# An attention block with group norm: the first tiles reordered, and the last products taken as channels by queries

**Trace summary.** How to read it: one execution, slowest core, us unless ns; L and a number is a source line. 1 busy time by engine, 2 the same in 40 slices (tenths; PEclk the granted TensorE clock), 3 DMA queues, 4 the chain that set the end, 5 groups by cost and what they waited for, 6 DMA issues and landing times.

```text
span 125.5 us, 3198 instructions
## 1 busy us (share of the span) xinstructions
PE 114.0 (91%) x1193; PEld 79.2 (63%) x1193; DVE 96.1 (77%) x240; ACT 90.8 (72%) x126; POOL 87.4 (70%) x73
## 2 busy tenths in 40 slices
PE   5987976869999999999999999999999999998981
PEld 2442544547767777666656776776567867776970
DVE  3688799999776967988669579775695887776832
ACT  3039499499987878777897878878878788788200
POOL 2054079489999998999759988998666666766000
PEclk9999999999999999999999999999999999999999
DMA  4594007968889998999999999999999999999602
GB/s 112 140 341 161 0 4 133 174 116 166 167 60 205 194 179 145 239 193 190 132 261 195 140 202 235 193 139 213 214 173 124 208 230 196 123 209 227 168 5 84
DMA packets 67728, 20.66 MB, mean 165 GB/s; under 512 B 65409, under 2 KB 66177, under 8 KB 67713
## 3 DMA queue, kind: packets, MB, share of 16 engines
q1 hardware_dynamic: 67280, 20.46, 87.2%
q10 hardware_dynamic: 432, 0.00, 0.2%
HBM read 2.36 MB, written 2.10 MB: 36 GB/s over the span
## 4 chain that ended last, share of the span: by engine, by line
PE 71%; DVE 10%; POOL 6%; issue 4%; DMA 4%; ACT 3%; POOLq 0%; DVEq 0%
PE scores L743 10%; PE o_ps L761 10%; PE scores L745 10%; PE scores L744 10%; PE o_ps L769 10%; PE o_ps L762 9%; DVE row_max L539 4%; DMA ptT<-p_hl 4%; POOL p_hl L342 3%; PE scores L787 3%; PE o_ps L782 2%; DVE t_lo L527 2%; ACT z_hi L406 1%; PE misc L728 1%; PE misc L727 1%
## 5 line engine op out<-in xcount | busy, mean ns | idle before, releaser
L342 POOL TENSOR_TENSOR p_hl<-probs,p_hl 128x1024 f16<-128x1024 f32 x31 | 66.1, 2135 | 13.7 <-ACT p_hl L432 13.6
L539 DVE TENSOR_REDUCE row_max<-scores 128x1 f32<-128x1024 f32 x32 | 39.1, 1221 | 17.2 <-PE scores L745 17.0
L425 ACT ACTIVATE probs<-scores,exp_bias,esc 128x1024 f32<-128x1024 f32 x32 | 38.5, 1203 | 14.6 <-DVE exp_bias L544 14.6
L432 ACT ACTIVATE p_hl<-probs 128x1024 f16<-128x1024 f32 x32 | 33.8, 1057 | 1.0
L761 PE MATMUL o_ps<-v_hi,ptT 128*128 128x128 f16 x256 | 32.0, 219 | 1.7 <-issue 1.3
L762 PE MATMUL o_ps<-v_lo,ptT 128*128 128x128 f16 x256 | 32.0, 219 | 0.0
L761 PEld LDWEIGHTS o_ps<-v_hi,ptT 128*128 128x128 f16 x256 | 24.9, 98 | 8.2 <-issue 6.0
L743 PE MATMUL scores<-z_hi,t_hi 128*128 128x512 f16 x64 | 24.3, 379 | 2.6 <-ACT probs L425 1.7
L762 PEld LDWEIGHTS o_ps<-v_lo,ptT 128*128 128x128 f16 x256 | 25.0, 98 | 2.3
L745 PE MATMUL scores<-z_hi,t_lo 128*128 128x512 f16 x64 | 24.2, 379 | 0.0
L744 PE MATMUL scores<-z_lo,t_hi 128*128 128x512 f16 x64 | 24.2, 379 | 0.0
(11 more groups left out here) (134 smaller groups left out, 138.4 us busy)
## 6 DMA issues: line engine op xcount, KB each, us to landing
out_dram<-out_sb SPq DMA_DIRECT2D x7, 256.0 KB, 2.6
x_sb<-in_x_dram SPq DMA_DIRECT2D x3, 512.0 KB, 4.5
ptT<-p_hl SPq DMA_TRANSPOSE x61, 3.4
x_sb<-in_x_dram SPq DMA_DIRECT2D x2, 256.0 KB, 3.2
out_dram<-out_sb SPq DMA_DIRECT2D x1, 192.0 KB, 2.0
wqkv_sb<-in_L_conv_w_qkv_dram SPq DMA_DIRECT2D x1, 128.0 KB, 3.7
wp_sb<-in_L_conv_w_proj_dram SPq DMA_DIRECT2D x1, 64.0 KB, 3.4
wqkv_sb<-in_L_conv_w_qkv_dram SPq DMA_DIRECT2D x1, 64.0 KB, 3.1
```

The costliest lines, as they stand in the source:

```text
L342: nc.gpsimd.tensor_tensor(p_hl[:, g % RING, 1], probs[:, g % RING], p_hl[:, g % RING, 0], ALU.subtract).then_inc(plo_ready, 1)
L425: nc.scalar.activation(probs[:, g % RING], scores[:, g % SLOTS], ACT.Exp, bias=exp_bias[:, g:g + 1], scale=esc[:], accum_out=row_sum[:, g: ...
L432: nc.scalar.activation(p_hl[:, g % RING, 0], probs[:, g % RING], ACT.Copy).then_inc(phi_ready, 1)
L539: nc.vector.tensor_reduce(row_max[:, g:g + 1], scores[:, g % SLOTS], AX_X, ALU.max).then_inc(max_ready, 1)
```

**Starting point.**

| what | value |
| --- | --- |
| time, median of 3 runs | 129.59 us (128.44 to 129.79) |
| the profiled execution's own time, beside its span | 127.29 us, 125.5 us |
| TensorE busy in the span | 114.0 us (91%) |
| VectorE, ScalarE, GpSimd busy in the span | 96.1, 90.8, 87.4 us |
| TensorE busy in 20 to 26 us | 4.53 of 6.00 us |
| TensorE busy in 26 to 52, 52 to 78, 78 to 104 us | 24.57, 25.45, 25.57 of 26.00 us each |
| GpSimd busy in 26 to 52, 52 to 78, 78 to 104 us | 24.76, 22.33, 19.62 of 26.00 us each |
| share of the 16 DMA engines in 26 to 52, 52 to 78, 78 to 104 us | 0.98, 1.08, 1.06 |
| TensorE busy in 113.4 to 120, 120 to 125.5 us | 5.57 of 6.60, 2.40 of 5.50 us |
| granted TensorE clock, mean | 0.999 |

**Reference program.**

```python
h = x.reshape(B, GROUPS, C // GROUPS, N)
mu = h.mean(axis=(2, 3), keepdims=True)
var = h.var(axis=(2, 3), keepdims=True)
h = ((h - mu) * jax.lax.rsqrt(var + EPS)).reshape(B, C, N) * gamma[None, :, None] + beta[None, :, None]
qkv = (jnp.einsum('oc,bcn->bon', w_qkv, h) + b_qkv[None, :, None]).reshape(B, 3, C, N)
q, k, v = (qkv[:, i].transpose(0, 2, 1) for i in range(3))
attn = jax.nn.softmax(jnp.einsum('bqc,bkc->bqk', q, k) / jnp.asarray(C, x.dtype) ** 0.5, axis=-1)
out = jnp.einsum('bqk,bkc->bqc', attn, v).transpose(0, 2, 1)
out = jnp.einsum('oc,bcn->bon', w_proj, out) + b_proj[None, :, None]
return x + out.reshape(B, C, H, W)
```

**Patch.** The first part reorders what lies between the first tiles: the cast to `ident16` goes to VectorE's start, the inputs' statistics, the low halves of t and V, and the products for them take other places, the first score matmuls of an image wait for the high half of t alone until the third, and products with V wait for one half of V at a time. The second part is the tail: the low halves of tiles 29 and 30 are turned by TensorE too and moved by VectorE and ScalarE, the low half of tile 31 is made by GpSimd, and the last four products with V have V as the stationary operand, so that they come as channels by queries. Their inverse sums are spread over the partitions by a product with a scaled identity (`spread`), and VectorE multiplies by them; no turn follows.

```diff
...
 LAST = G - 1
+LATE = G - 4
...
+            if g == LAST - 2:
+                return misc[:, which].bitcast(F16)
             return scores[:, g % SLOTS, which * HALF:(which + 1) * HALF].bitcast(F16)
...
                                  ).then_inc(hi_transposed[g % RING], 16)
-                if g < LAST:
+                if g < LAST - 2:
                     sp.wait_ge(plo_ready, g + 1)
...
                 b, s = divmod(g, TILES)
-                if g < LAST:
-                    p_low(g)
+                p_low(g)
+                if g == LATE - CT:
+                    pool.wait_ge(wout_ready, 1)
+                    nc.gpsimd.tensor_scalar(w_ident[:], ident32[:], w_out[:], None, ALU.mult).then_inc(wident_ready, 1)
                 if g == 1:
...
                     shift(1)
-                if g in (2, 3):
-                    normalise(1, g - 2)
                 if g in (3, 4):
+                    normalise(1, g - 3)
                     z_low(1, g - 3)
...
                     v_high(0, 1)
-                if s in (1, 2) and b >= 1:
-                    v_high(b, s - 1)
-                if g in (2, 3):
-                    z_high(1, g - 2)
+                if s in (0, 1) and b >= 1:
+                    v_high(b, s)
+                if g in (3, 4):
+                    z_high(1, g - 3)
                 if s in (6, 7) and b + 1 < B:
...
+            def late_sums(pair):
+                act.wait_ge(spread_psum, pair * 2 + 2)
+                nc.scalar.activation(late_rinv[:, pair * 2:pair * 2 + 2], misc[:, 0, pair * 2 * P:(pair * 2 + 2) * P],
+                                     ACT.Copy).then_inc(spread_ready, 1)
+            late_sums(0)
+            act.wait_ge(lo_turned, 2)
+            act.wait_ge(lo_moved, 1)
+            act.wait_ge(pv_ready, LAST - PT_RING)
+            nc.scalar.activation(ptT[:, (LAST - 1) % PT_RING, 1].rearrange("p k q -> p (k q)"),
+                                 turned_half(LAST - 1, 1), ACT.Copy).then_inc(lo_moved, 1)
             act.wait_ge(hi_turned, 2)
...
                                  ).then_inc(hi_moved, 1)
+            late_sums(1)
...
                                     1.0 / GROUP, None, ALU.mult).then_inc(const_dve, 1)
+            nc.vector.tensor_copy(ident16[:], ident32[:]).then_inc(ident16_ready, 1)
             dve.wait_ge(gcol_loaded, 16)
...
                 dve.wait_ge(rinv_ready, g + 1)
+                if g >= LATE:
+                    dve.wait_ge(spread_ready, (g - LATE) // 2 + 1)
+                    if g < LATE + 2:
+                        dve.wait_ge(turned, g - 1)
+                    else:
+                        dve.wait_ge(out_ready, g - 1)
+                    nc.vector.tensor_tensor(oT_sb[:, g % 2], o_ps[:, g % 2, 0:P], late_rinv[:, g - LATE], ALU.mult
+                                            ).then_inc(oT_ready, 1)
+                    return
                 if g == 0:
...
             def add_input(g):
-                dve.wait_ge(turned, g + 1)
+                if g < LATE:
+                    dve.wait_ge(turned, g + 1)
+                    channels = o_ps[:, g % 2, P:2 * P]
+                else:
+                    dve.wait_ge(oT_ready, g + 1)
+                    channels = oT_sb[:, g % 2]
                 cols = slice(g * P, (g + 1) * P)
-                nc.vector.scalar_tensor_tensor(out=out_sb[:, cols], in0=o_ps[:, g % 2, P:2 * P], scalar=bo[:],
+                nc.vector.scalar_tensor_tensor(out=out_sb[:, cols], in0=channels, scalar=bo[:],
                                                in1=x_sb[:, cols], op0=ALU.add, op1=ALU.add).then_inc(out_ready, 1)
...
+                if s == 1 and b >= 1:
+                    t_low(b, 1)
+                if s in (2, 3) and b >= 1:
+                    v_low(b, s - 2)
+                if s in (4, 5) and 1 <= b < B - 2:
+                    channel_stats(b + 2, s - 4)
+                if s == 6 and b + 2 < B:
+                    group_mean(b + 2)
+                if s == 7 and b + 2 < B:
+                    group_var(b + 2)
+                if g == 3:
+                    group_mean(1)
                 maxima(g)
-                if g >= 1:
+                if s == 7 and b + 1 < B:
+                    t_low(b + 1, 0)
+                if 1 <= g < LAST:
                     inverse_sum(g - 1)
                 if g == 0:
-                    t_low(0, 1)
                     dve.wait_ge(wmax_psum, 1)
...
                     nc.vector.reciprocal(w_inv[:], w_max[:, 2:3]).then_inc(winv_ready, 1)
+                    t_low(0, 1)
                 if g == 1:
...
                 if g == 2:
-                    nc.vector.tensor_copy(ident16[:], ident32[:]).then_inc(ident16_ready, 1)
                     dve.wait_ge(bo_psum, 1)
...
                     nc.vector.tensor_tensor(bo[:], bp_c[:], o_ps[:, 0, 0:1], ALU.add).then_inc(bo_ready, 1)
-                    group_mean(1)
+                if g == 3:
+                    group_var(1)
                     v_low(0, 0)
-                    group_var(1)
                     v_low(0, 1)
-                if s in (2, 3) and b >= 1:
-                    v_low(b, s - 2)
-                if b + 2 < B:
-                    if s in (3 if b == 0 else 1, 4):
-                        channel_stats(b + 2, s // 4)
-                    if s == 5:
-                        group_mean(b + 2)
-                    if s == 6:
-                        group_var(b + 2)
-                if s == 7 and b + 1 < B:
-                    t_low(b + 1, 0)
-                if s == 0 and b >= 1:
-                    t_low(b, 1)
+                if g in (4, 5):
+                    channel_stats(2, g - 4)
+            def move(g, which, turned_so_far, moved_so_far, moved):
+                dve.wait_ge((hi_turned, lo_turned)[which], turned_so_far)
+                wait(dve, moved, moved_so_far)
+                dve.wait_ge(pv_ready, g - PT_RING + 1)
+                nc.vector.tensor_copy(ptT[:, g % PT_RING, which].rearrange("p k q -> p (k q)").bitcast(U32),
+                                      turned_half(g, which).bitcast(U32)).then_inc(moved, 1)
+            add_input(LAST - 5)
             scale_output(LAST - 4)
-            add_input(LAST - 5)
-            dve.wait_ge(hi_turned, 1)
-            dve.wait_ge(pv_ready, LAST - PT_RING)
-            nc.vector.tensor_copy(ptT[:, (LAST - 1) % PT_RING, 0].rearrange("p k q -> p (k q)").bitcast(U32),
-                                  turned_half(LAST - 1, 0).bitcast(U32)).then_inc(hi_moved, 1)
+            inverse_sum(LAST - 1)
+            move(LAST - 2, 1, 1, 0, lo_moved)
+            move(LAST - 1, 0, 1, 0, hi_moved)
             add_input(LAST - 4)
...
             scale_output(LAST - 3)
-            dve.wait_ge(phi_ready, LAST + 1)
-            dve.wait_ge(lo_transposed[LAST % RING], 16 * (LAST // RING))
-            dve.wait_ge(plo_ready, LAST)
-            nc.vector.tensor_tensor(p_hl[:, LAST % RING, 1], probs[:, LAST % RING], p_hl[:, LAST % RING, 0],
-                                    ALU.subtract).then_inc(plo_ready, 1)
+            add_input(LAST - 3)
             scale_output(LAST - 2)
-            add_input(LAST - 3)
-            dve.wait_ge(lo_turned, 1)
-            nc.vector.tensor_copy(ptT[:, LAST % PT_RING, 1].rearrange("p k q -> p (k q)").bitcast(U32),
-                                  turned_half(LAST, 1).bitcast(U32)).then_inc(lo_moved, 1)
             add_input(LAST - 2)
+            move(LAST, 1, 3, 2, lo_moved)
             scale_output(LAST - 1)
+            add_input(LAST - 1)
             scale_output(LAST)
-            add_input(LAST - 1)
             add_input(LAST)
...
                 b, s = divmod(g, TILES)
-                pe.wait_ge(tlo_ready, t_part(b, s // CT) if g else 1)
+                if s == 0:
+                    pe.wait_ge(thi_ready, t_part(b, 0) if b else 1)
+                else:
+                    pe.wait_ge(tlo_ready, t_part(b, s // CT))
                 wait(pe, exp_ready, g - SLOTS + 1)
...
                     nc.tensor.matmul(dst, t_hi[:, rows], z_lo[:, cols], start=False, stop=False)
+                    if s == 0 and half == 0:
+                        pe.wait_ge(tlo_ready, t_part(b, 0) if b else 1)
                     last = nc.tensor.matmul(dst, t_lo[:, rows], z_hi[:, cols], start=False, stop=True)
...
-                wait(pe, out_ready, g - 1)
-                pe.wait_ge(vlo_ready, b * 2 + 2)
+                if g < LATE + 2:
+                    wait(pe, out_ready, g - 1)
+                else:
+                    pe.wait_ge(oT_ready, g - 1)
+                def product(weights, v, start, stop):
+                    a, b = (v, weights) if g >= LATE else (weights, v)
+                    return nc.tensor.matmul(dst, a, b, start=start, stop=stop)
...
                 for k in range(TILES):
+                    if g % TILES == 0 and k % CT == 0:
+                        pe.wait_ge(vlo_ready, b * 2 + k // CT + 1)
```

(65 more changed lines are left out.)

**Estimate beforehand.** The prediction took TensorE to set the time from about 26 to 113 us, with time won only in the first tiles and tail. It summed 129.6 - 1.9 (first tiles) - 0.3 (tail) = 127.4 us, range 125.4 to 129.3 us.

**Outcome.** Change in run time: -3.4%.

The changed kernel took 124.83 us as the median of four runs, against 129.05 us for four runs of the kernel before: ratio 0.9655, interval 0.9558 to 0.9752. The profiled executions took 124.38 us (span 122.6 us) and 127.29 us (span 125.5 us), a ratio of 0.977. The smaller difference is the better guide to the gain: three later sets of 19, 11 and 11 runs of the kernel before had medians of 128.41, 128.27 and 128.41 us, so the four runs of it counted here lay high. In the nine traces of this case the first scores begin from 11.9 to 13.9 us after the start, whatever the kernel; where they begin late, the warm-up matmuls ahead of them run at half pace for longer.

What follows compares the result with a forecast made beforehand.

Steps and rivals of the forecast that it cites:

- between the first tiles and the tail there is no time to win: From about 26 to 113 us: TensorE, busy 75.6 of 78 us, sets the time, so nothing is won there.
- The cast, and the wait for the bias `bo` behind it: First tiles: the `ident16` cast moved to VectorE's start wins 1.3 us of TensorE's 1.5 us wait for `bo`.
- the earlier maximum: First tiles: tile 3's maximum ahead of V's low halves wins 0.7 us of TensorE's 1.7 us wait for an exponential.
- The two small terms in this sum: First tiles: first scores on the high half alone give 0.2 us; nearly saturated GpSimd may take back 0.3 us.
- the removed turn: Tail: the turn behind the last scaling, 0.34 us, goes from the chain; counted as 0.3 us won.
- The picture of the chain: Tail: the late low half's transpose, 4.69 us, leaves the chain; TensorE's products, turns and spreads end about where they did.
- The strongest way to no gain: GpSimd and transposes, nearly saturated from 26 to 52 us, eat the early gain; turns lengthen the tail 1 us: 130.0 us.
- The sum, 129.6 - 1.9 - 0.3 = 127.4 us: Whole kernel: 129.6 us before, less 1.9 us in the first tiles and 0.3 us in the tail, gives 127.4 us.

**Why the prediction fell short.**

The main cause of the gain is the first tiles. With their reordering alone the kernel took 0.9835 of the time before, and its end, counted from the scores of tile 0, came 1.69 us earlier; with the cast to `ident16` moved alone it came 1.53 us earlier. The whole change brought the end 2.83 us forward. The first tiles' gain reached the end through the stream of transposes: in the kernel before and with the first tiles alone the end came 5.39 us behind the landing of the last transposed low half, that of tile 30, and this landing came 1.69 us earlier. The step of the prediction that failed is that between the first tiles and the tail there is no time to win.

- *The cast, and the wait for the bias `bo` behind it: 1.3 us, and with the earlier maximum 1.9 us in all.* Right in mechanism, and near in size: 2.26 us at tile 5, of which 1.69 us reached the end. Before, the cast lasted from 20.42 to 22.24 us, to 0.08 us past the end of a subtraction on GpSimd (20.04 to 22.16 us); alone at the start it took 0.22 us. The Trainium skill, "SBUF — State Buffer", section "Who interferes with whom", says that a cast on VectorE can need the port pair that GpSimd holds for a whole instruction, and then waits for its end; the trace agrees, 1.82 us beside GpSimd against 0.22 us without it. The two small terms in this sum, 0.2 us for starting the first scores on the high half and 0.3 us taken back by GpSimd, no run takes apart.
- *Only the first tiles and the tail have time to win, since TensorE was busy for 75.6 of 78 us between.* This is the step that failed: it put the joins between images at nothing. Three pieces of VectorE's work for images 1 to 3 moved ahead of the maximum, and nothing else, took the kernel before to 0.9917 of its time (0.9874 to 0.9959). In the whole change TensorE's lead grew from 2.26 us at tile 5 to 4.21 us at tile 22. How much of that is kept shows in two runs. With those three pieces put back behind the maximum in the changed kernel, tile 22 came 1.16 us later, but the end only 0.04 us later (110.71 us against 110.67 us): what they won was waited away for transposes, 2.2 us of waits instead of 1.0 us. The other new joins won time that lasted: the kernel with the three pieces put back was 1.10 us ahead of the one with the first tiles alone at tile 22, before any of the new tail runs, and as much at the end, where the new tail has a part; TensorE's waits for the sum that frees an accumulator were down from 1.8 to 0.6 us. With the old tail, too, the fastest run with all reorderings took 124.54 us, the fastest with the first tiles alone 125.37 us. Busy times hid these gaps, for a matmul's modelled length (0.22 us where the next begins 0.055 us later) runs on into the next gap.
- *Tail: the products, turns and spreads end where they end now, so count only the removed turn, 0.3 us.* The size held: the tail alone gave 0.35 us. The picture of the chain did not. A transpose still stands in it, that of tile 29's high half, 4.93 us from issue to landing, and from the scores of tile 31 to the end the changed kernel needs 15.93 us against 15.00 us before. Whether the new tail is worth more on the earlier loop stays open. All reorderings with the old tail ended 1.58 us behind the whole change in the one profile taken, but there TensorE, after a wait of 2.28 us for a transpose, ran 3.4 us at a granted clock of 0.50, which by estimate costs 1.7 us; a run of the same kernel with a mean clock of 1.000 took 124.54 us, against 124.22 to 125.28 us for the runs of the whole change counted in its ratio.
- *The strongest way to no gain: GpSimd and the transposes keep the old pace and eat the early gain, which gives 130.0 us.* The transposes ate a part: of TensorE's lead of 4.21 us at tile 22, 2.83 us were left at the end. They did not eat the gain of the first tiles, with which their own stream starts earlier: in the whole change by 2.11 us at tile 5, and still by 2.09 us at tile 29. (The terms of that rival, no early gain, 1 us more of tail and 0.3 us less for the turn, add up to 130.3 us.)
- *The sum, 129.6 - 1.9 - 0.3 = 127.4 us.* It missed in two places. The gain was 2.83 us and not 2.2 us: 1.69 us for the first tiles, 0.35 us for the tail alone, and 0.79 us that neither gives by itself, for which the sum has no term. The rest of the 2.6 us between 127.4 and the measured 124.83 us, about 2 us, lies in where the sum starts and in how few runs stand on either side: 129.59 us is a median of three runs, while later sets of 19, 11 and 11 runs of the same kernel had medians of 128.41, 128.27 and 128.41 us, and its profiled execution took 127.29 us.

Left open: why the transposes could not go faster once TensorE led them. The DMA engines' share was 1.05 to 1.13 in the windows from 26 to 104 us, and moving the loop's stores off the issuing queue won 0.6 us at most; the engines' limit itself was argued, not isolated. Open too is how the 0.79 us divide between the joins and the tail, as no run has the first tiles and the new tail without the other joins. All times counted from tile 0 rest on the profile of one execution of each kernel.

**What to carry to other kernels.**

A busy share of 97% on TensorE does not prove that nothing can be won there: gaps are read from start to start, not from busy time. Where a second stream (here the transposes) runs nearly full beside the engine that bounds the kernel, ask of every gain whether it moves that stream too: what started both earlier was kept here, and a part of what only sped up the engine came back as waits at the end. A long small operation on VectorE beside a GpSimd instruction deserves a look at when that instruction ends. And a sum should not start from a median of three runs when single runs of one kernel scatter from 127.3 to 129.8 us, more than the gain that is forecast; counting from a fixed event in the profile leaves the scatter of the start out.

**What the runs showed of the hardware.**

- A 128x128 cast from float32 to float16 on VectorE took 1.82 us beside a GpSimd subtraction and 0.22 us without one.
- A transpose of a 128x1024 float16 half took a median of 3.4 us from issue to landing, but 4.7 to 5.3 us for the one that the end waited on in seven of the nine traces; back to back, the issues stood 1.33 to 1.43 us apart.
- After TensorE had waited 2.28 us, in a stretch busy for 1.39 of 3.50 us, its granted clock stood at 0.50 for 3.4 us, and the spacing of the matmuls doubled from 0.055 to 0.11 us, the lower of the two levels (1.2 GHz instead of 2.4 GHz).
- The prologue's pace differs between executions. Its warm-up matmuls of 512 columns lay 0.22 us apart from 7.45 us on in the kernel before, whose first scores began at 11.95 us. With the cast alone moved the granted clock was 0.50 from 7.78 to 11.20 us, they lay 0.43 us apart there, and the first scores began at 12.92 us. In the changed kernel with three pieces put back they were still 0.43 us apart at 12.5 us, and the first scores began at 13.92 us.
